# Context statistics taken ahead and the scale moved in a mixture-of-experts stage

**Profiler page.** One profiled execution on the slowest core, in us unless ns is written; L12 is line 12 of the kernel. 1 busy time (PEld: TensorE's weight loads), 2 busy tenths in 40 slices (PEclk: granted clock), 3 DMA queues, 4 the chain that ended last, 5 costly groups with the idle time before them and its releaser, 6 DMA issues.

```text
span 1290.4 us, 32747 instructions
## 1 busy us (share of the span) xinstructions
PE 1018.2 (79%) x10207; PEld 804.8 (62%) x10207; DVE 817.6 (63%) x3173; ACT 557.6 (43%) x1662; POOL 569.8 (44%) x1124
## 2 busy tenths in 40 slices
PE   2799999999999886665475376666756999999997
PEld 1777777677777666541054254545445888888886
DVE  7655555555555547673388898999984555555554
ACT  5533333333333334352355687878864222222221
POOL 4199877777777614101116848485792000000000
PEclk9855555555555556557688587787866999999999
DMA  4000000000000000100030000000000000000001
GB/s 171 1 1 0 0 0 0 0 0 0 0 0 0 0 25 25 65 1 0 13 151 1 1 2 1 2 1 2 1 1 1 1 0 0 0 0 0 0 0 65
DMA packets 2869, 17.12 MB, mean 13 GB/s; under 512 B 896, under 2 KB 1024, under 8 KB 1920
## 3 DMA queue, kind: packets, MB, share of 16 engines
q1 hardware_dynamic: 2816, 16.52, 3.3%
HBM read 14.42 MB, written 2.10 MB: 13 GB/s over the span
## 4 chain that ended last, share of the span: by engine, by line
PE 26%; DVE 12%; POOL 8%; issue 3%; ACT 1%; DVEq 0%; POOLq 0%; ACTq 0%
PE bank L1183 14%; PE bank L1176 9%; DVE bn L428 2%; DVE R L720 2%; POOL rs L441 2%; POOL rs L512 1%; POOL ring L521 1%; DVE mv L432 1%; DVE ring L708 1%; POOL nm L439 1%; POOL ve L440 1%; PE bank L1107 1%; DVE attn_top L697 1%; DVE ring L685 1%; POOL ve L511 0%
## 5 line engine op out<-in xcount | busy, mean ns | idle before, releaser
L1183 PE MATMUL bank<-zT_high_,weights_halves 128*128 x512 | 165.0, 404 | 11.0 <-ACTq L305 11.0
L968 ACT ACTIVATE ring<-bank 128x512 f32<-128x512 f32 x128 | 76.6, 599 | 220.3 <-PE bank L1183 220.3
L1626 PE MATMUL bank<-awb,W1B 128*128 128x4 f16 x4096 | 150.2, 167 | 0.5 <-DVE awb L1492 0.5
L1626 PEld LDWEIGHTS bank<-awb,W1B 128*128 128x128 f16 x4096 | 131.1, 105 | 24.3 <-issue 21.7
L1567 ACT ACTIVATE h<-bank,b_h 128x32 f32<-128x32 f32 x128 | 36.7, 287 | 232.9 <-PE bank L1641 232.9
L782 DVE TENSOR_TENSOR ring<-ring,bank 128x512 f32<-128x512 f32 x128 | 88.1, 688 | 72.4 <-ACT ring L968 37.9
L1176 PEld LDWEIGHTS bank<-W1B,ring 128*128 128x128 f32 x1024 | 122.9, 192 | 4.3
L1176 PE MATMUL bank<-W1B,ring 128*128 128x128 f32 x1024 | 123.3, 275 | 0.0
L1495 DVE TENSOR_REDUCE nmax<-bank 32x1 f32<-32x64 f32 x128 | 27.2, 212 | 133.9 <-PE bank L1647 133.9
L770 DVE SCALAR_TENSOR_TENSOR X<-bank,R,X 128x128 f32 x256 | 72.1, 344 | 62.1 <-PE bank L1176 62.1
L1183 PEld LDWEIGHTS bank<-zT_high_,weights_halves 128*128 128x128 f32 x512 | 92.9, 190 | 28.0 <-issue 11.1
(11 more groups left out here) (348 smaller groups left out, 2401.3 us busy)
## 6 DMA issues: line engine op xcount, KB each, us to landing
X<-x_dram SPq DMA_DIRECT2D x4, 512.0 KB, 5.9
R<-ctxT_dram SPq DMA_DIRECT2D x1, 2048.0 KB, 12.8
R<-ctx_tok_dram SPq DMA_DIRECT2D x1, 2048.0 KB, 8.0
R<-condb_dram SPq DMA_DIRECT2D x1, 2048.0 KB, 8.8
W1B<-wgu_dram SPq DMA_DIRECT2D x1, 2048.0 KB, 13.3
out_dram<-X SPq DMA_DIRECT2D x1, 2048.0 KB, 6.3
W1B<-wgf_dram SPq DMA_DIRECT2D x1, 1024.0 KB, 5.3
W1B<-wdn_dram SPq DMA_DIRECT2D x1, 1024.0 KB, 15.2
```

The lines of the kernel that those rows point to most:

```text
L968: act.activation(ring[f][e % 2][:], bank[f][:], ACT.Silu).then_inc(S("ffn_silu"), 1)
L1183: last = mm(ps, wgu2[w_][:, e, at:at + P], zT2[z_][:, ds(n * 512, 512)], start=(i == 0), stop=(i == 2))
L1626: last = mm(psC[g][:, 4 * p:4 * p + 4], EWp[i][:, g * (BG // 2) + p, :], awb[g][:, 2 * p:2 * p + 2, :].rearrange("p b k -> p (b k)"), star ...
```

**Old kernel.**

- Time before, median of 3 runs: 1292.93 us (1292.37 to 1293.51)
- The profiled execution: its time, and its span: 1292.31 us, 1290.4 us
- Stage 6, from the first product of TensorE to the end of the last scale: 575.86 to 642.46 us
- TensorE (PE) busy over the span: 1018.2 us (79%)
- VectorE (DVE), ScalarE (ACT), GpSimd (POOL) busy: 817.6, 557.6, 569.8 us
- Granted TensorE clock in 580 to 590, 590 to 600, 600 to 610 us: 0.84, 0.67, 0.79 of full
- The same in 610 to 620, 620 to 630, 630 to 640 us: 0.66, 0.73, 0.50 of full

**Task.**

```python
gg = jnp.einsum('enc,ech->enh', expert_inputs, w_gate)   # 16 experts, 512 rows, 128 -> 64
h = jnp.einsum('enc,ech->enh', expert_inputs, w_fc)
h = jax.nn.silu(gg) * h
o = jnp.einsum('enh,ehc->enc', h, w_proj)                 # 64 -> 128
```

```python
x_in = _ln(x, lnkv_g, lnkv_b)      # needs the variance of each of 4096 rows of 128
```

**Modification.** VectorE now takes the statistics of groups 0 and 1 before the first round, and in round p those of group p + 2, between its product and its copy. ScalarE scales group p in round p between its Silu and its copy, where it had scaled group p - 1 ahead of the Silu of round p; the scale after the last round is gone. GpSimd's and TensorE's programs are the same.

```diff
+            def ctx_stats(n):
+                u = n % 2
+                for q in range(TPG):
+                    own.do(dve.bn_stats(bnx[:, u * TPG + q], ctxk[:, n * TPG + q]))
+                own.sync()
+                for q in range(TPG):
+                    last = dve.bn_aggr(mvx[:, n * TPG + q], bnx[:, u * TPG + q])
+                last.then_inc(S("ctx_stats"), 1)
+
+            dve.wait_ge(s_ctxk, 16)
+            ctx_stats(0)
+            ctx_stats(1)
             for p in range(E0 // 2):
                 u = p % 2
                 dve.wait_ge(S("fc"), p + 1)
@@
                 tt(ring[1][u][:], ring[0][u][:], bank[2 + u][:], ALU.mult).then_inc(S("gated"), 1)
+                if p + 2 < NG:
+                    ctx_stats(p + 2)
                 dve.wait_ge(S("down"), 2 * p + 1)
                 dve.tensor_copy(OT[:, 2 * p], bank[4 + 2 * u][:].rearrange("p (b s) -> p b s", s=CAP))\
                     .then_inc(S("out_even"), 1)
-                if p == 0:
-                    dve.wait_ge(s_ctxk, 16)
-                for q in range(TPG):
-                    own.do(dve.bn_stats(bnx[:, u * TPG + q], ctxk[:, p * TPG + q]))
-                own.sync()
-                for q in range(TPG):
-                    last = dve.bn_aggr(mvx[:, p * TPG + q], bnx[:, u * TPG + q])
-                last.then_inc(S("ctx_stats"), 1)
             phase_end(dve, 6)
@@
             for p in range(E0 // 2):
                 u = p % 2
-                if p:
-                    scale_ctx(p - 1)
                 act.wait_ge(S("gate"), p + 1)
                 if p >= 2:
                     act.wait_ge(S("gated"), p - 1)
                 act.activation(ring[0][u][:], bank[u][:], ACT.Silu).then_inc(S("silu"), 1)
+                scale_ctx(p)
                 act.wait_ge(S("down"), 2 * p + 2)
                 act.activation(OT[:, 2 * p + 1], bank[5 + 2 * u][:].rearrange("p (b s) -> p b s", s=CAP), ACT.Copy)\
                     .then_inc(S("out_odd"), 1)
-            scale_ctx(NG - 1)
             phase_end(act, 6)
```

**Estimate beforehand.** A ring of dependences, not an engine, was taken to bound stage 6. Seven rounds save 31 us and the stage's end 3.9, together 35, cut to 33 for a few low-clock rounds: 1260 us, range 1256 to 1274.

**Outcome.** Faster: a run takes 2.8% less time than it did.

The kernel took 1256.31 us (median of 4 runs, 1255.59 to 1256.89) against 1292.65 us before (4 runs, 1291.10 to 1293.51). The ratio is 0.972, with a 95% interval of 0.9703 to 0.9737: 36.3 us less.

The account below looks back on a forecast made before the run.

Parts of the forecast that it names:

- the ring: Stage 6: down, copy, statistics, reciprocal root, scale, Silu, product, next down; this chain of dependences, not an engine, sets 7.73 us rounds.
- What leaves the ring: Statistics, root and scale, between the end of ScalarE's copy and the start of Silu: 3.96 us a round fall away.
- The moved work has room: ScalarE waits 1.8 us or more after Silu, the scale takes 1.28; VectorE needs under 4.2 us a round.
- probably far less: VectorE's work a round in stage 6, guessed to lie well below the stated limit of 4.2 us.
- The round: Time from one down to the next in stage 6: from 7.73 us to about 3.3, saving 31 us over seven.
- The four pieces: What stays between downs: copy 0.60, Silu 0.57, product 0.69, down 1.13 us at the high clock, 2.99 us.
- hand-overs: Passing work between engines within a stage 6 round: brings the remaining 2.99 us to about 3.3.
- The clock: TensorE in stage 6: high level expected for most rounds; low throughout would save 18 us in all, giving 1275.
- The end of the stage: After the last down, a copy alone replaces statistics, root and scale: stage 6 ends 3.9 us sooner.
- The sum: Whole kernel: 31 us from seven rounds and 3.9 at the stage's end, together 35; 33 us after a clock allowance.
- low-clock rounds: A few stage 6 rounds with TensorE at the low clock, allowed for by lowering the saving from 35 to 33 us.
- opposite case: Following stage gets the low clock longer, gives all 33 us back, near 1293 us; within 0.2% 0.02, slower 0.01.

**Why the prediction was right, and where it was mis-sized.**

The main cause: in the kernel before, every round of the experts' stage ran through the context's statistics, its reciprocal root and its scale, one behind the other, between the copies of one round and the Silu of the next. One such round in the timeline of the kernel before (L633 VectorE's copy, L638 and L641 the statistics, L481 and L482 the root), up to the scale that starts at 586.18 us:

```profile
582.77 0.69 DVE L633 COPY R<-bank 128x512 f32<-128x512 f32 x1 [2.43 <-PE bank L1049]
...
583.38 0.86 DVE L638 BATCH_NORM_STATS2 bnx<-R 128x6 f32<-128x128 f32 x4
...
584.27 0.38 DVE L641 BATCH_NORM_AGGREGATE mvx<-bnx 128x2 f32<-128x6 f32 x4
584.81 0.23 POOL L481 TENSOR_SCALAR sdx<-mvx 128x4 f32<-128x4 f32 x1 [8.79 <-DVE mvx L641]
585.12 1.04 POOL L482 TENSOR_TENSOR rsx<-sdx,mhalf 128x4 f32<-128x4 f32 x1
```

With statistics taken two groups ahead and the scale put behind Silu, this work runs beside the ring, which is then down, ScalarE's copy, Silu, product and the next down. A round (the time from one down to the next) fell from 7.73 to 3.12 us, the seven rounds from 54.12 to 21.85 us, and the kernel from 1292.65 to 1256.31 us.

- **What bounds the stage.** The prediction said that a ring of dependences binds, not an engine. That held. With TensorE's granted clock raised from 0.71 to 1.00 by added products alone, and the order left as it was, a round still took 7.11 us and the kernel 1287.27 us. After the change it holds too: the last two downs, with no gate and fc between them, start 3.12 us apart like the others.
- **What leaves the ring.** The 3.96 us between the end of ScalarE's copy and its Silu were to fall away. Measured against the old order at the high clock it was 3.98 us a round (49.74 less 21.85 us over seven rounds). Both parts of the change are needed for it. With the scale moved behind Silu alone the kernel took 1296.13 us, since the scale still waited for the root of its own round, with ScalarE idle for 6.28 us ahead of it. With the statistics taken two groups ahead alone it took 1265.71 us, with a round of 4.27 us, since the scale of 1.27 us was still ahead of Silu.
- **The moved work has room.** It had: ScalarE was still idle for 0.88 us before its copy, VectorE for 0.52 us before its product. For VectorE the prediction did not show this: its bound, under 4.2 us of work a round, lies above the round of 3.3 us that it forecast, and the rest was a guess ("probably far less"). The guess was right: copy 0.69, product 0.69 and statistics 0.87 + 0.38 are 2.63 us of a round of 3.12. The place of the statistics matters a little: two groups ahead, but behind VectorE's copy, they hold the next product back, and a round takes 3.67 us in the timeline. The kernel then took 1258.36 us, 2 us more, though the intervals of the two ratios overlap.
- **The round.** Forecast 3.3 us, measured 3.12. The four pieces were right (copy 0.60, Silu 0.59, product 0.69, down 1.13 us, together 3.01); the 0.3 us for hand-overs was the mis-sized term and measured 0.11. The hand-overs from engine to engine take 0.06 to 0.09 us each, 0.22 us together, but ScalarE's Silu starts 0.49 us after its copy of 0.60 us starts, so the two overlap by 0.11 us, and this pays for half of them. Seven times the 0.18 us between 3.3 and 3.12 is 1.3 us.
- **The clock.** The prediction expected the high level in most rounds and took 2 us off the gain for a few at the low one. None was: the granted clock was 1.00 from the first down to the start of the eighth, the 2.4 GHz level, and every down but the eighth took 1.13 us. The gain of the clock inside the rounds was 4.38 us (54.12 us before, 49.74 us in the old order with TensorE's waits filled). The downs, the only work of TensorE in the ring, account for it: the first seven took 12.31 us together before, and 7 x 1.13 = 7.91 us after, 4.40 less. The Trainium skill, page "TensorE: Matmul & The Clock Gate", Part 1, says that the slow state is the default and that activity releases it; this case agrees, with a granted clock of 0.71 before, where TensorE waited 2.5 to 6 us for each of VectorE's products, and 1.00 after, where these waits are gone.
- **The end of the stage.** Forecast 3.9 us sooner; the stretch from the eighth down's end to the next stage's first VectorE instruction fell from 5.90 to 2.05 us, 3.85 less.
- **The sum.** Forecast 33 us less, 1260 us; measured 36.3 us less, 1256.31 us, only 0.3 us above the lower end of the range. The two mis-sized terms, hand-overs (1.3 us) and low-clock rounds (2 us), make up the difference; the rest (0.81 us sooner at the first down, 0.20 at the eighth, 1.23 later behind the stage) nearly cancels. The prediction's opposite case was that the next stage, granted the low clock for longer, gives all 33 us back. It did not: from the next stage's first VectorE instruction to the end the granted clock was 0.87 in both kernels. The 1.23 us there lie within the spread of this part, 645.79 to 647.92 us over the profiles of all six kernels, none of which changes it.

One thing the prediction did not say is why a down costs its whole 1.13 us for both copies, though VectorE's copy waits for the first of the two experts only. Where both engines stand idle until the down, their copies start 0.04 us apart (582.77 us on VectorE and 582.81 us on ScalarE, in the kernel before): the two experts' products end together. The Trainium skill, page "TensorEngine Tiling (Array Packing)", Key Properties, says that "Tiles operate independently"; two products of 64 rows each that end together agree with that, though no run took them apart.

**What to carry to other kernels.**

Where side work is interleaved with a loop, look for a hand-over between engines that goes through it: here three small pieces on three engines, none of them busy for more than 1.3 us, cost 3.98 us a round because they stood one behind the other in the ring. Take the producer rounds ahead and put the consumer behind what the ring waits for; one without the other gave nothing (scale moved alone, 1296.13 us) or some 26 of the 36 us (statistics moved alone, 1265.71 us). Before crediting a higher clock, fill TensorE's waits in the old order with products whose result is overwritten and time that: here it gave 4.3 of 36 us.

**What the runs showed of the hardware.**

- TensorE kept its high level through regular waits in two of the kernels: with the statistics alone moved, 1.27 us idle in each round of 4.27 us, the granted clock was 0.99 from the first down to the start of the eighth, and with the old order filled by added products, 1.5 us idle in 7.11 us, it was 1.00. In the kernel before, with waits of 2.5 to 6 us, it was 0.71, and downs took 1.13 to 2.08 us.
- Instructions that followed each other on one engine without a wait between them overlapped by about a tenth of a microsecond: Silu started 0.49 us after the start of a copy of 0.60 us, and VectorE's statistics 0.60 us after the start of a copy of 0.69 us.
